# A filter row spread inside SBUF instead of through DRAM, at the start of a separable long convolution

### What does this kernel compute?

```python
# x: (4, 64, 256, 256); z: (1, 256, 33); order 64
def _implicit_filter(z, w1, b1, w2, b2, w3, b3, wo, freq, t, deltas):
    h = jnp.sin(freq * (z @ w1 + b1))
    h = jnp.sin(freq * (h @ w2 + b2))
    h = jnp.sin(freq * (h @ w3 + b3))
    h = h @ wo
    decay = jnp.exp(-t * jnp.abs(deltas))
    return h * decay
...
k = jnp.einsum('ijk,imk->ijmk', hx, hy)[0]
k = jnp.transpose(k, (2, 0, 1))
k_f = jnp.fft.rfft2(k, s=(fft_size, fft_size)) / fft_size
u_f = jnp.fft.rfft2(x.astype(jnp.float32), s=(fft_size, fft_size))
y = jnp.fft.irfft2(u_f * k_f, s=(fft_size, fft_size))[..., :L, :L]
out = y + x * bias[:, None, None]
```

### What was edited?

TensorE makes channel 0's X row a second time, on all 128 partitions (the output weights of that channel broadcast over the columns). VectorE multiplies it by the decay into `row0`, and four transfers inside SBUF, two issued by SyncE and two by ScalarE, write the shifted rows into `t_stage`, each from one partition to 32. The rows of all channels now lie in SBUF with one channel on each partition and their zeros behind them, and are stored in one piece for each filter, Y's first. The separate store of zeros is gone, the bias is loaded after the first x tiles, the fourth x tile moves ahead of the matrices read from DRAM, and 14 warm-up products stand before the first product instead of 18.

```diff
-WARM_END = 18
+WARM_END = 14
+
+
+SOURCES = 4
...
-        decay_sb = sb("decay_sb", [P, 2, H])
+        decay_sb = sb("decay_sb", [C, 2, 2, H])
+        decay0 = sb("decay0", [P, 2, H])
...
-        grow = sb("grow", [P, 2, H])
+
+        grow = sb("grow", [C, 2, GROW])
+        row0 = sb("row0", [P, GROW])
...
         def layer_product(l, f):
-            return psz[:, l % 2, f, 0, 0:H]
+            return psz[:, f, l % 2, 0, 0:H]
+
+        def row_products(f):
+
+            return psz[0:C, f, :, 0, 0:H]
+
+        row0_products = psy[:, 1, :, 0, 0:H]
+
+        def spread(source):
+
+            group = P // SOURCES
+            row = row0[4 * source:4 * source + 1, :]
+            src = bass.AP(row.tensor, row.offset + group * source, [row.ap[0], [1, group], [1, S]])
+            return t_stage[group * source:group * source + group, 0, 0, :], src
...
+            def load_one(c, f):
+                src = bass.AP(grev.tensor, (f * C + c) * GROW, [[1, P], [1, S]])
+                sp.dma_start(t_stage[:, c, f, :], src).then_inc(t_landed[c], 16)
+
             def store_rows(f):
-                for g, part in enumerate(halves):
-                    dst = bass.AP(grev.tensor, f * C * GROW + g * H, [[GROW, C], [1, H]])
-                    sp.dma_start(dst, grow[part, f, :]).then_inc(rows_stored[f], 16)
+                sp.wait_ge(rows_ready[f], 2)
+                sp.dma_start(grev[f * C:f * C + C, :], grow[:, f, :]).then_inc(rows_stored[f], 16)
 
             for f in range(2):
                 sp.dma_start(nets[:, f, :], networks[f, :, :]).then_inc(nets_landed[f], 16)
-            sp.dma_start(decay_sb[:, :, :].rearrange("p f k -> p (f k)"), decay).then_inc(tables_landed, 16)
-            sp.wait_ge(idle_ready, 1)
-            dst = bass.AP(grev.tensor, S, [[GROW, P], [1, P]])
-            sp.dma_start(dst, idle[:, 0:2 * P].bitcast(F32)).then_inc(zeros_stored, 16)
-            sp.dma_start(bias_bc[:, :], bias.partition_broadcast(P)).then_inc(bias_landed, 16)
+            sp.dma_start(decay_sb[:, :, :, :].rearrange("c f g k -> c (f g k)"), decay).then_inc(tables_landed, 16)
+            first_decay = decay[0:1, 0:S].rearrange("o k -> (o k)").partition_broadcast(P)
+            sp.dma_start(decay0[:, :, :].rearrange("p g k -> p (g k)"), first_decay).then_inc(tables_landed, 16)
             for q in range(3):
                 load_x(0, q)
             load_side(0, 0)
-            sp.wait_ge(rows_ready[0], 1)
+            sp.dma_start(bias_bc[:, :], bias.partition_broadcast(P)).then_inc(bias_landed, 16)
+            sp.wait_ge(row0_ready, 2)
+            for source in range(SOURCES // 2):
+                dst, src = spread(source)
+                sp.dma_start(dst, src).then_inc(t_first_landed, 16)
+            store_rows(1)
             store_rows(0)
-            sp.wait_ge(rows_ready[1], 1)
-            store_rows(1)
-            sp.wait_ge(zeros_stored, 16)
-            sp.wait_ge(rows_stored[0], 32)
-            first = bass.AP(grev.tensor, 0, [[1, P], [1, S]])
-            sp.dma_start(t_stage[:, 0, 0, :], first).then_inc(t_first_landed, 16)
-            sp.wait_ge(rows_stored[1], 32)
-            second = bass.AP(grev.tensor, C * GROW, [[1, P], [1, S]])
-            sp.dma_start(t_stage[:, 0, 1, :], second).then_inc(t_landed[0], 16)
-            load_t(0, 1)
             load_x(0, 3)
+            sp.wait_ge(rows_stored[1], 16)
+            load_one(0, 1)
+            sp.wait_ge(rows_stored[0], 16)
+            load_one(1, 0)
+            load_one(1, 1)
             load_side(0, 1)
             load_x(0, 4)
             load_t(0, 2)
...
+            def first_row():
+
+                for g, rows in enumerate(halves):
+                    mm = pe.matmul(row0_products[:, g, :], weights[0][LAYERS][rows, 0:1].broadcast_to([ORDER, P]),
+                                   hidden[rows, 0, :], start=True, stop=True)
+                mm.then_inc(row0_product, 1)
...
-                    for rows in halves:
+                    if l == LAYERS and f == 0:
+                        first_row()
+                    for g, rows in enumerate(halves):
                         k = slice(rows.start, rows.start + E) if l == 0 else rows
                         src = zt[f][k, :] if l == 0 else hidden[k, f, :]
-                        mm = pe.matmul(layer_product(l, f)[rows, :], weights[f][l][k, :], src,
-                                       start=True, stop=True)
+                        to = row_products(f)[:, g, :] if l == LAYERS else layer_product(l, f)[rows, :]
+                        mm = pe.matmul(to, weights[f][l][k, :], src, start=True, stop=True)
...
-                act.wait_ge(t_landed[c % TURN], 16 * (i + c // TURN + 1))
+
+                act.wait_ge(t_landed[c % TURN], 16 * (i + c // TURN + (2 if c % TURN == 1 else 1)))
...
+            act.wait_ge(row0_ready, 2)
+            for source in range(SOURCES // 2, SOURCES):
+                dst, src = spread(source)
+                act.dma_start(dst, src).then_inc(t_first_landed, 16)
             split_x(0, 0)
             split_x(0, 1)
-            act.wait_ge(t_first_landed, 16)
+            act.wait_ge(t_first_landed, 16 * SOURCES)
             nc.scalar.copy(t_hi[:, 0, 0, :], t_stage[:, 0, 0, :]).then_inc(first_hi, 1)
             nc.scalar.copy(t_raw[:, 0, 0, :], t_stage[:, 0, 0, H:S]).then_inc(first_raw, 1)
             act.wait_ge(t_landed[0], 16)
...
+            nc.vector.memset(row0[:, S:GROW], 0.0).then_inc(row0_ready, 1)
+            for f in range(2):
+                nc.vector.memset(grow[:, f, S:GROW], 0.0).then_inc(rows_ready[f], 1)
...
-            dve.wait_ge(tables_landed, 16)
+            dve.wait_ge(tables_landed, 32)
+            dve.wait_ge(row0_product, 1)
+            nc.vector.tensor_tensor(backwards(row0[:, 0:S].rearrange("p (g k) -> p g k", g=2)), row0_products,
+                                    decay0[:, :, :], ALU.mult).then_inc(row0_ready, 1)
             for f in range(2):
                 dve.wait_ge(mlp_product[f], LAYERS + 1)
-                nc.vector.tensor_tensor(backwards(grow[:, f, :]), layer_product(LAYERS, f), decay_sb[:, f, :],
+                row = backwards(grow[:, f, 0:S].rearrange("c (g k) -> c g k", g=2))
+                nc.vector.tensor_tensor(row, row_products(f), decay_sb[:, f, :, :],
                                         ALU.mult).then_inc(rows_ready[f], 1)
...
-    decay = decay_table(seq, channels, 2 * seq).reshape(2, channels, 2, H)[:, :, ::-1].transpose(2, 1, 0, 3)
+    decay = decay_table(seq, channels, 2 * seq).reshape(2, channels, 2, H)[:, :, ::-1].transpose(1, 0, 2, 3)
```

More of the change, by code:

```diff
@@ L110, in build_program @@
         rows_stored = [sem(f"rows_stored{f}") for f in range(2)]
-        zeros_stored = sem("zeros_stored")
+        row0_product = sem("row0_product")
+        row0_ready = sem("row0_ready")
         x_landed = [sem(f"x_landed{q}") for q in range(PAIRS)]
@@ L523 @@
         given("bias_dram", inputs["L0_conv_bias"]),
-        given("decay", decay.reshape(P, seq)),
+        given("decay", decay.reshape(channels, 2 * seq)),
     ]
```

### Where does the old version spend its time?

One profiled execution on the slowest core, in us unless ns is written; L12 is line 12 of the kernel. 1 busy time (PEld: TensorE's weight loads), 2 busy tenths in 40 slices (PEclk: granted clock), 3 DMA queues, 4 the chain that ended last, 5 costly groups with the idle time before them and its releaser, 6 DMA issues.

```text
span 584.3 us, 11699 instructions
## 1 busy us (share of the span) xinstructions
PE 576.6 (99%) x3782; PEld 518.1 (89%) x3783; DVE 474.2 (81%) x734; ACT 272.8 (47%) x521; POOL 0.2 (0%) x4
## 2 busy tenths in 40 slices
PE   8899999999999999999999999999999999999997
PEld 3799999999999999999999999999999999999996
DVE  5588888888888888888888888888888888888885
ACT  2545545545545545545445445445445444444441
POOL 0000000000000000000000000000000000000000
PEclk9999999999999999999999999999999999999999
DMA  5899999999999999999999999999999999999943
GB/s 193 265 407 413 414 414 413 413 415 416 414 411 398 382 380 386 393 393 385 389 385 377 411 384 379 401 378 371 400 380 399 400 379 382 391 378 403 391 163 144
DMA packets 73767, 218.98 MB, mean 375 GB/s; under 512 B 7456, under 2 KB 24608, under 8 KB 73760
## 3 DMA queue, kind: packets, MB, share of 16 engines
q1 hardware_dynamic: 73760, 218.89, 97.8%
HBM read 151.56 MB, written 67.31 MB: 375 GB/s over the span
## 4 chain that ended last, share of the span: by engine, by line
PE 97%; DVE 1%; DMA 1%; issue 0%; SPq 0%; ACT 0%; DVEq 0%
PE psz L253 19%; PE psy L299 15%; PE psy L301 15%; PE psy L300 15%; PE psz L252 10%; PE psz L251 10%; PE psz L250 10%; DMA t_stage<-filters_reversed 1%; PE psy L228 0%; DVE turns L393 0%; DMA filters_reversed<-grow 0%; DVE rest L399 0%; DVE whole L396 0%; DVE reduced L402 0%; DVE y_out L450 0%
## 5 line engine op out<-in xcount | busy, mean ns | idle before, releaser
L352 ACT CAST z_hi<-psz 128x512 fp32r<-128x512 f32 x256 | 150.2, 587 | 288.5 <-PE psz L253 288.5
L433 DVE TENSOR_TENSOR z_lo<-psz,z_hi 128x512 fp32r<-128x512 f32 x256 | 176.5, 690 | 81.0 <-ACT z_hi L352 81.0
L450 DVE SCALAR_TENSOR_TENSOR y_out<-x_side,bias_bc,psy 128x512 f32<-128x512 f32 x256 | 190.1, 743 | 14.6 <-PE psy L301 0.5
L253 PE MATMUL psz<-t_raw,x_raw 128*128 128x128 f32 x1022 | 196.3, 273 | 0.0
L250 PE MATMUL psz<-t_hi,x_hi 128*128 128x256 f32 x511 | 175.1, 343 | 0.0
L299 PE MATMUL psy<-z_hi,t_hi 128*128 128x512 f32 x384 | 162.3, 423 | 0.0
L253 PEld LDWEIGHTS psz<-t_raw,x_raw 128*128 128x128 f32 x1022 | 158.6, 191 | 0.0
L301 PE MATMUL psy<-z_lo,t_hi 128*128 128x512 f32 x384 | 150.7, 393 | 0.0
L300 PE MATMUL psy<-z_hi,t_lo 128*128 128x512 f32 x384 | 150.0, 390 | 0.0
L252 PE MATMUL psz<-t_hi,x_lo 128*128 128x256 f32 x511 | 144.7, 283 | 0.0
L251 PE MATMUL psz<-t_lo,x_hi 128*128 128x256 f32 x511 | 143.9, 282 | 0.0
(11 more groups left out here) (33 smaller groups left out, 35.8 us busy)
## 6 DMA issues: line engine op xcount, KB each, us to landing
x_raw<-x_dram SPq DMA_DIRECT2D x128, 512.0 KB, 8.2
x_side<-x_turned_dram SPq DMA_DIRECT2D x128, 512.0 KB, 9.1
out_dram<-y_out SPq DMA_DIRECT2D x128, 512.0 KB, 7.4
t_stage<-filters_reversed SPq DMA_DIRECT2D x63, 256.0 KB, 8.7
nets<-networks SPq DMA_DIRECT2D x2, 194.0 KB, 2.5
t_stage<-filters_reversed SPq DMA_DIRECT2D x2, 128.0 KB, 3.3
decay_sb<-decay SPq DMA_DIRECT2D x1, 128.0 KB, 2.8
filters_reversed<-grow SPq DMA_DIRECT2D x4, 32.0 KB, 1.9
```

Of the source, the lines that this page charges most:

```text
L253: return pe.matmul(ps[:, 0:H], raw, t_raw[:, c, f, :], start=False, stop=True)
L352: nc.scalar.copy(z_hi[:, s, :, a, :], psz[:, s, a, :, :]).then_inc(z_hi_done, 1)
L433: nc.vector.tensor_tensor(z_lo[:, s, :, a, :], psz[:, s, a, :, :], z_hi[:, s, :, a, :].bitcast(F32), ALU.subtract).then_inc(z_lo_done, 1)
L450: nc.vector.scalar_tensor_tensor(out=y_out[:, q, a, :, :], in0=x_side[:, side_slot(q), a, :, :], scalar=scale, in1=psy[:, s, a, :, :], op0 ...
```

### How fast was the old version?

| quantity | value |
|---|---|
| median of 3 runs (lowest, highest) | 588.37 us (587.4, 588.58) |
| the profiled execution | 586.38 us, span 584.3 us |
| busy: TensorE, VectorE, ScalarE | 99%, 81%, 47% of the span |
| TensorE in the 40 slices of the span | 8 in the first, 7 in the last, 9 in all between |
| granted clock of TensorE | 9 in every slice |
| DMA | mean 375 GB/s over the span |
| chain that ended last, by engine | TensorE 97%, VectorE 1%, DMA 1% |
| evacuation `z_hi<-psz` on ScalarE, 256 times | 587 ns each |
| subtraction `z_lo<-psz,z_hi` on VectorE, 256 times | 690 ns each |
| x tile, 512 KB, 128 times | 8.2 us from issue to landing (median) |
| row stores `filters_reversed<-grow`, 32 KB, 4 times | 1.9 us from issue to landing (median) |

### What did the forecast say?

TensorE, busy from 18 us on, was taken as the bound: the first product starts 2.3 us earlier, but Y's late filter leaves about 1.4 to 1.5 us of gain from 588.37 us, giving 586.9 us, range 585.5 to 588.3.

### What happened to the run time?

About level: a run takes 0.41% more time than it did.

The kernel after takes 589.74 us (median of 8 runs, 589.13 to 591.73), the kernel before 587.64 us in the same comparison (586.45 to 588.66): the ratio is 1.0041, with a 95% interval of 1.0024 to 1.0058. The change makes the kernel 2.1 us slower. The profiled execution after took 589.35 us, with a span of 587.6 us against 584.3.

What follows compares the result with a forecast made beforehand.

Steps and rivals of the forecast that it cites:

- The direction: Whole kernel: faster, 586.9 us against 588.37, with a chance of 0.57 for faster by over 0.2%.
- Y's wait: ScalarE evacuates the first product only after Y's filter is cast; the second stage then begins at 21.0 us, before at 22.45.
- where the sum ended: At the start of the second stage, 21.0 us instead of 22.45: a kept gain of about 1.4 to 1.5 us.
- A term put at nothing: TensorE works without pause from 18 us to its last product, so only the products' start and a wait just after move.
- Y's matrix: the landing: Y's row stored behind two spreads, landing near 15.2 us; its load, behind a 512 KB x transfer, lands near 18.2.
- The first product: TensorE's first product, freed from X's chain through DRAM, starts near 15.5 us, 2.3 us earlier than 17.82.
- The products of zeros: 14 warm-ups on TensorE before the first product: some 3.2 us, from 12.4 to 15.5 us.
- the spreads: Transfers inside SBUF, two per queue: about 0.5 us of issue each, 1.9 us to land, landing at 14.6 us.
- The strongest way to the other side: Slow one-partition reads delay Y's filter to 21.5 us, second stage about 1.6 us later: 590.0 us; slower had chance 0.08.

### Why was the prediction wrong?

**The direction.** The forecast was 586.9 us, a gain of 1.4 to 1.5 us; measured were 589.74 against 587.64 us, a loss of 2.1. The main cause: the change brings forward only the first of the four filter matrices that the first pairs need. The other three, Y's of channel 0 and both of channel 1, still go through DRAM and now land later: Y's is cast 7.74 us after the last network product instead of 7.17, channel 1's 12.14 instead of 10.40. TensorE starts earlier and then has to wait for them. With these three filled early from other data, and all else of the change in place, the kernel took 585.57 us, 0.9969 of the kernel before, and no wait was left behind the first product.

**The steps that failed: Y's wait, and where the sum ended.** The prediction let Y's matrix hold only ScalarE's evacuations, put the second stage of the first pair at 21.0 us, 1.45 us sooner than before, and took that as kept. The second stage started at 23.91, 1.46 us later than before. TensorE itself waits for Y's matrix, already ahead of pair 1's first stage, which doesn't read it: it stood idle for 1.79 us there, and then ran at half clock, so that the 4.46 us from pair 1's first product to channel 1's became 6.06. And channel 1's matrices did not stand in the sum at all. Before, they were cast at 22.16 us, the x tile behind them on ScalarE and VectorE was split at 24.33 (23.64 and 0.69), and channel 1's first stage started at 24.60: a slack of 0.27 us. No start of the first product, however early, could be worth more than that unless these matrices came earlier as well. They were cast 1.7 us later instead, and the x tile was split at 26.32, so that channel 1's first stage could not have started before about 26.4 us, 1.8 later than before, whatever Y's did. With Y's wait and the half clock on top it started at 26.91 (14.90 against 12.84 us after the last network product).

**A term put at nothing: the end.** The prediction said that the change could move only the start of the products and a new wait just after it. The wait for the last output store became longer too, 3.0 us instead of 2.0. From channel 1's first stage to the end of the execution go 562.4 to 562.6 us in the kernel after and in all six others that have the change, 561.7 and 561.8 in the kernel before and in the one that moves only an x tile in it. That is some 0.7 us. Its cause is open, and no run takes it away.

**Y's matrix: the landing mis-sized.** Y's matrix was said to land near 18.2 us; it landed at 19.73. Three terms were too small: the issue of two spreads ahead of the store (1.44 us, not 1.0), the store with its issue (2.70 us, not 2.4) and the load (3.52 us, where 1.4 for the x tile and 1.7 gave 3.1). What the prediction adds behind the landing (0.41, 0.29, 2 x 0.59 and 0.69 us) leads to 20.8 rather than 21.0, which decides nothing here.

**The first product: right mechanism, size off.** It was put at 15.5 us and came at 16.50, 1.32 us sooner than before. The products of zeros ended near 15.56 (12.37 and 3.19), as forecast; the spreads had landed at 15.95, when the cast began, instead of 14.6.

**The strongest way to the other side** was put at 590.0 us, by slow spreads that hold up Y's store until its matrix lands at 21.5. The time came out within 0.3 us of that by luck, the way only in part: the spreads were slow, but Y's landed at 19.73, and channel 1's matrices and the end, which that way left out as well, have their share.

**The half clock, a suspect that fell.** After the 1.79 us wait for Y's matrix TensorE ran at a granted clock of 0.50 until near 26 us. With eight products of zeros in that wait the clock stayed at 1.00, and the kernel still took 590.75 us. With the wait for Y moved behind pair 1's first stage it took 590.67. Each time TensorE waited for channel 1 instead, 1.40 and 2.35 us. In the kernel after itself, the three of eight executions with a mean clock of 0.998 or more, which leaves no room for such a stretch (it loses 0.3% of the span), took 589.13 to 590.66 us, the five with 0.995 or 0.997 589.33 to 591.73. With channel 1 filled early as well as Y's wait moved, Y's matrix held the second stage for 2.32 us, in an execution of 588.07 us (median 591.29). Two late arrivals stand one behind the other: to take away the wait for Y gained nothing at channel 1's first stage beyond 0.2 us, to take away channel 1's lateness as well as that wait 1.1 of the 2.06 us. Y's matrix early with channel 1's late was not tried.

**Why the matrices came later.** The first row load from DRAM is issued at 16.21 us, where it was 14.18: it waits for Y's store, which is issued behind two spreads and lands at 16.19. The x tile of 512 KB also goes ahead of the rows in the queue. With the tile put back behind them, the row load was issued no sooner (4.22 us after the last network product, 4.20 with the tile ahead), but channel 1's matrices were cast 11.01 us after that product instead of 12.14, though the median of 589.66 us (ratio 1.0032, interval 1.0018 to 1.0047) does not show that as a gain in time. The same tile moved ahead in the kernel before cost 1.7 us (589.37 against 587.65). How the loss divides among the tile, the later stores and the slow row loads is left open.

### What carries over to other kernels?

When a start-up is shortened, list every tile that the first few steps need, with its landing and the slack of the work that reads it: the gain ends at the smallest slack, here 0.27 us for channel 1. Read the order of the queue after the change as carefully as the chain that it shortens, since what is put ahead of a load on the path delays all that is behind. When two late arrivals stand in a row, removing one moves the wait and proves nothing about the other; remove all of them first to see what the gain could have been. And compare the end of the execution too, not only the place of the change.

### What did the runs show of the hardware that was not expected?

- Row loads with overlapping sources keep the DMA engines busy and move little: at 19 to 21 us after, while these loads landed, the busy share was 0.82 and 0.68 at 90 and 56 GB/s, where 24 to 25 us, with x tiles, had 418 GB/s at 1.09. Their landing varies with what stands around them: the first load of 128 KB took 3.07 us before, with row loads behind it, 4.26 us with an x tile behind it, and Y's, ahead of which the x tile stood each time, was cast 7.74 us after the last network product in the kernel after and 9.15 in the one with Y's wait moved and channel 1 filled early.
- The spread inside SBUF was not quick: from the issue at 11.97 us to the cast at 15.95 went 3.98 us, while SyncE needed 0.60 and 0.84 us to issue its two transfers, against 0.58 us for an x tile of 512 KB.
- An idle stretch of 1.79 us was followed by the lower clock in the profiled execution after; with waits of 1.40 and 2.09 us and 18 products of zeros ahead, the clock stayed at 1.00 in the profiled execution, as it did with longer waits of 2.35 and 2.32 us and 14 products ahead in two other kernels. Over the ten executions of the kernel with Y's wait moved and channel 1 filled early the mean clock was 0.999 in four and 0.996 or 0.997 in six.
- The last output store landed later in every kernel with the change. In their traces a packet of 8 KB of an instruction queue begins just as that store ends (at 585.74 us after), and the store's last packet of 4 KB lands 0.67 us behind the others, at 586.42. In the two kernels without the change the instruction packet begins 2.6 us after the store has landed. That the one causes the other is not tested.
